# Group matrix and channel places built on GpSimd, two packs on ScalarE's queue, and fillers in groups of 7, 3 and 1

## The diff under test

- `same` and `member` are no longer loaded or multiplied. GpSimd fills a 96 x 96 tile with ones and makes from it, by three selections over partition and column index, the one-hot places (`places`), a half-open band (`below`) and the group matrix (`same`). VectorE sums `places` over the groups into `member`.
- The loads of `spread` and `member`, the matmul `group_matrix` and the copy `copy_same` are gone.
- The early pack is the first transfer of ScalarE's queue, the next pack the second; it was the third of SyncE's queue, where the late pack moves up one place.
- GpSimd clears `kx1` and the tail of `p1` after the first inverse roots instead of before.
- Fillers: 8 before and 6 between the first gathers become 7 before, 3 between and 1 behind.

```diff
@@ sync
-            sp.dma_start(packed["next_s"][:, :], next_).then_inc(next_in, 16)
@@ gpsimd
             pool.memset(zero[:, :], 0.0).then_inc(pool_fills, 1)
+
+            pool.memset(ones_s[:, :], 1.0).then_inc(ones_done, 1)
+            pool.wait_ge(ones_done, 1)
+            pool.affine_select(places[:, :, :].rearrange("p j g -> p (j g)"), ones_s[:, :], [[-1, PER_GROUP], [-PER_GROUP, GROUPS]], ALU.is_equal, 0.0, base=0, channel_multiplier=1).then_inc(places_done, 1)
+            pool.affine_select(below[:, :, :].rearrange("p g j -> p (g j)"), ones_s[:, :], [[-PER_GROUP, GROUPS], [0, PER_GROUP]], ALU.is_ge, 0.0, base=0, channel_multiplier=1).then_inc(places_done, 1)
+            pool.wait_ge(places_done, 2)
+            pool.affine_select(same[0:C, :, :].rearrange("p g j -> p (g j)"), below[:, :, :].rearrange("p g j -> p (g j)"), [[PER_GROUP, GROUPS], [0, PER_GROUP]], ALU.is_ge, 0.0, base=PER_GROUP - 1, channel_multiplier=-1).then_inc(same_done, 1)
             for i in range(MINE):
                 pool.memset(top0[i][:, :, :], 0.0).then_inc(pool_fills, 1)
             pool.memset(vx0[:, :, :, :, :], 0.0).then_inc(pool_fills, 1)
+            pool.wait_ge(pool_fills, SMALL)
+            inverse_root(0, 0)
+            inverse_root(0, 1)
+            pool.wait_ge(xhat[0][1], 1)
             for i in range(MINE):
                 pool.memset(kx1[i][:, :, :, :], 0.0).then_inc(pool_fills, 1)
             for i in range(MINE):
                 pool.memset(p1[i][:, :, :, KEYS:SLOT], 0.0).then_inc(pool_fills, 1)
-            pool.wait_ge(pool_fills, SMALL)
-            inverse_root(0, 0)
-            inverse_root(0, 1)
-            pool.wait_ge(xhat[0][1], 1)
@@ scalar
-            def copy_same():
-                act.wait_ge(same_full, 1)
-                act.activation(same[0:C, :, :].rearrange("p g j -> p (g j)"), scores[0:C, 0, 0:C], ACT.Copy).then_inc(same_done, 1)
-
-            act.dma_start(const["spread"][0:GROUPS, :], late[0:GROUPS, columns(LATE)[0]["spread"]]).then_inc(spread_in, 16)
-            ident = columns(NEXT)[0]["ident"].start
-            act.dma_start(member[:, :], next_[0:PER_GROUP, ident:ident + PER_GROUP].unsqueeze(0).broadcast_to([GROUPS, PER_GROUP, PER_GROUP]), allow_slow_non_contiguous=True).then_inc(member_in, 16)
             act.dma_start(packed["early_s"][:, :], early).then_inc(early_in, 16)
+            act.dma_start(packed["next_s"][:, :], next_).then_inc(next_in, 16)
             load_table()
-            copy_same()
@@ vector
+            def places_sum():
+                dve.wait_ge(places_done, 1)
+                dve.tensor_reduce(member[:, :], places[:, :, :], AX.X, ALU.add).then_inc(member_done, 1)
-                dve.wait_ge(member_in, 16)
+                dve.wait_ge(member_done, 1)
+            places_sum()
             stats(0, 0)
@@ tensor
-            def group_matrix():
-
-                pe.wait_ge(spread_in, 16)
-                mm(scores[0:C, 0, 0:C], const["spread"][0:GROUPS, :], const["spread"][0:GROUPS, :]).then_inc(same_full, 1)
-
-            keep_awake(8, turned[1])
-            group_matrix()
+            keep_awake(7, turned[1])
             gather_stats(0, 0)
-            keep_awake(6, turned[1])
+            keep_awake(3, turned[1])
             gather_stats(0, 1)
+            keep_awake(1, turned[1])
             project_k0(0)
```

More of the change, by code:

```diff
@@ L90, in program @@
         member = sb("member", [C, PER_GROUP])
+        ones_s = sb("ones_s", [C, PER_GROUP * GROUPS])
+        places = sb("places", [C, PER_GROUP, GROUPS])
+        below = sb("below", [C, GROUPS, PER_GROUP])
         heads3 = sb("heads3", [128, IN0])
@@ L129, in program @@
         work = [works[:, n, :] for n in range(2)]
-        spread_in, member_in, early_in, next_in, late_in, near_in = (sem(n) for n in ("spread_in", "member_in", "early_in", "next_in", "late_in", "near_in"))
-        same_full, same_done, last_turned, band_done, bias_in, heads_done, wqk_done = (sem(n) for n in ("same_full", "same_done", "last_turned", "band_done", "bias_in", "heads_done", "wqk_done"))
+        early_in, next_in, late_in, near_in = (sem(n) for n in ("early_in", "next_in", "late_in", "near_in"))
+        ones_done, places_done, same_done, member_done, last_turned, band_done, bias_in, heads_done, wqk_done = (sem(n) for n in ("ones_done", "places_done", "same_done", "member_done", "last_turned", "band_done", "bias_in", "heads_done", "wqk_done"))
         x_in = [sem(f"x_in_{i}") for i in range(MINE)]
```

## The program it belongs to

```python
x = x + _L0_conv_ref(_gn(x), ...)   # 12 heads of 8, attention inside windows of 8 x 8
x = x + _L1_conv_ref(_gn(x), ...)   # 8 heads of 16, attention over the 3 x 3 neighbours

def _gn(v, G=32, eps=1e-05):
    B_, C_, H_, W_ = v.shape
    g = v.reshape(B_, G, C_ // G, H_, W_)
    m = jnp.mean(g, axis=(2, 3, 4), keepdims=True)
    s = jnp.var(g, axis=(2, 3, 4), keepdims=True)
    return ((g - m) / jnp.sqrt(s + eps)).reshape(v.shape)
```

## Where the time went without the edit

| what | us |
|---|---|
| time, median of 3 runs | 48.37 |
| the profiled execution's own time | 48.39 |
| its span on the slowest core (core 0) | 46.5 |
| spans of cores 0 to 7 | 46.5, 46.2, 44.5, 44.3, 46.3, 46.3, 45.9, 44.4 |
| TensorE busy on core 0 | 40.7 (87%) |
| VectorE, ScalarE, GpSimd busy | 24.4, 17.4, 10.9 |
| share of the chain of waits: TensorE, VectorE, transfers | 65%, 17%, 8% |
| the early pack (98 KB): issued at, median from issue to landing | 1.88, 3.8 |
| the next pack (162 KB): issued at, median from issue to landing | 1.64, 3.6 |

### Profiler output for the unedited kernel

How to read it: one execution, slowest core, us unless ns; L and a number is a source line. 1 busy time by engine, 2 the same in 40 slices (tenths; PEclk the granted TensorE clock), 3 DMA queues, 4 the chain that set the end, 5 groups by cost and what they waited for, 6 DMA issues and landing times.

```text
span 46.5 us, 1890 instructions; the slowest of 8 cores (44.3 to 46.5 us)
## 1 busy us (share of the span) xinstructions
PE 40.7 (87%) x809; PEld 27.5 (59%) x809; DVE 24.4 (52%) x65; ACT 17.4 (37%) x40; POOL 10.9 (23%) x38
## 2 busy tenths in 40 slices
PE   3999599987999999999999999999799994898800
PEld 1333325834688957986989454697468873574400
DVE  2950164366883620852033828395814799949510
ACT  0084230002398086003393053209973149532200
POOL 5990040222991000000000493406600000000000
PEclk9999999999999999999999999999999999999999
DMA  0496812222000000000000000000000000000122
GB/s 0 89 152 99 243 40 22 23 25 13 0 0 0 14 0 0 14 0 0 0 14 0 0 7 0 0 14 0 0 0 14 0 0 0 0 14 0 36 63 71
DMA packets 2567, 1.12 MB, mean 24 GB/s; under 512 B 1792, under 2 KB 2560, under 8 KB 2560
## 3 DMA queue, kind: packets, MB, share of 16 engines
q1 hardware_dynamic: 2256, 0.90, 10.4%
q10 hardware_dynamic: 304, 0.11, 1.5%
HBM read 0.82 MB, written 0.20 MB: 22 GB/s over the span
## 4 chain that ended last, share of the span: by engine, by line
PE 65%; DVE 17%; DMA 8%; issue 2%; ACTq 1%
PE turned L569 25%; PE scores L569 24%; PE work L569 12%; DMA member<-in_next 8%; DVE less L489 4%; DVE top L487 4%; DVE kx L448 2%; DVE att L502 2%; DVE vx L473 1%; DVE inv L500 1%; PE turned L748 1%; PE work L777 1%; ACTq L369 1%; PE scores L668 1%; DVE y L510 1%
## 5 line engine op out<-in xcount | busy, mean ns | idle before, releaser
L569 PE MATMUL turned<-const-bfloat16-1.0 128*128 128x512 bf16 x18 | 7.8, 573 | 0.8 <-PEq L905 0.8
L239 POOL TENSOR_TENSOR mv<-mv,power 96x1 f32<-96x1 f32 x4 | 2.2, 547 | 17.8 <-DVE mv L422 17.8
L569 PE MATMUL scores<-kx,q 32*32 32x120 f32 (+1 forms) x192 | 5.5, 289 | 0.5 <-DVE kx L448 0.5
L468 DVE TENSOR_REDUCE top<-scores 128x6 f32<-128x384 f32 x8 | 4.0, 554 | 3.0 <-PE scores L569 3.0
L569 PEld LDWEIGHTS scores<-kx,q 32*32 32x32 f32 (+1 forms) x192 | 3.6, 112 | 1.9 <-ACT q L292 1.0
L569 PEld LDWEIGHTS turned<-const-bfloat16-1.0 128*128 128x128 bf16 x18 | 2.3, 137 | 3.9 <-issue 3.7
L487 DVE TENSOR_REDUCE top<-scores 128x8 f32<-128x480 f32 x4 | 2.6, 655 | 1.8 <-PE scores L569 1.8
L245 POOL COPY halo<-xh 96x60 f32<-96x60 f32 x16 | 2.9, 233 | 2.3 <-DVE xh L435 2.3
L748 PE MATMUL turned<-next_s,p 128*128 128x128 f32 x16 | 2.5, 281 | 0.8 <-ACT p L354 0.7
L354 ACT ACTIVATE p<-less 128x480 f32<-128x480 f32 x4 | 2.4, 599 | 2.2 <-DVE less L489 2.1
L292 ACT ACTIVATE q<-work 128x256 f32<-128x256 f32 x2 | 0.8, 384 | 5.8 <-PE work L569 5.8
(11 more groups left out here) (113 smaller groups left out, 72.8 us busy)
## 6 DMA issues: line engine op xcount, KB each, us to landing
late_s<-in_late SPq DMA_DIRECT2D x1, 241.0 KB, 4.5
xin<-in_x SPq DMA_DIRECT2D x2, 96.0 KB, 2.1
out_dram<-y SPq DMA_DIRECT2D x2, 96.0 KB, 1.7
next_s<-in_next SPq DMA_DIRECT2D x1, 162.0 KB, 3.6
early_s<-in_early ACTq DMA_DIRECT2D x1, 98.0 KB, 3.8
near<-in_hot SPq DMA_DIRECT2D x4, 16.0 KB, 2.2
near<-in_pen SPq DMA_DIRECT2D x4, 7.5 KB, 2.2
late_s<-in_late ACTq DMA_DIRECT2D x1, 12.0 KB, 2.3
```

Of the source, the lines that this page charges most:

```text
L239: pool.tensor_tensor(mv[layer][i][:, 2:3], mv[layer][i][:, 1:2], power[:, :], ALU.pow).then_inc(rstd[layer][i], 1)
L468: dve.tensor_reduce(top0[i][:, :, at:at + 2 * SPOT + 1:SPOT], scores[:, g, 0:2 * HALF0].rearrange("p (a h k) -> p a h k", a=2, h=IN0), AX. ...
L569: return pe.matmul(out_, lhsT, rhs, start=start, stop=stop)
```

## On the chip

Slower: a run takes 7.2% more time than it did.

The changed kernel takes 51.88 us (median of four, 51.52 to 52.74) against 48.34: 1.072 times as long, 95% interval 1.065 to 1.079. The forecast was 46.3 us.

What follows compares the result with a forecast made beforehand. The start was taken to bound the kernel, and TensorE's clock the start. Moving the first key projection from 8.49 to 6.4, minus 2.1 us, gave 46.3 us against 48.34, between 45.5 and 47.3.

Steps and rivals of the forecast that it cites:

- the sum's close: First key projection, slowest core: its start moves from 8.49 to 6.4, minus 2.1 us, with nothing later taking it back.
- its way to slower: Projections and scores: fewer fillers keep one core's clock low until about 13 us, some 3 us more, 49.2; slower 0.06.
- Selections on GpSimd: Kernel start: a selection of 96 columns takes 0.2 to 0.5 us, so both tiles are there before 3 us.
- The first gather at about 3.9: First image's statistics: with both tiles there before 3 us, the gather runs at about 3.9 us.
- The early pack's weights: Ahead of the first projection: pack issued 1.1 us sooner, lands at about 4.6, weights ready before TensorE is free.
- The first projection at about 6.4: After the second gather: TensorE, past three fillers, the gather and one filler, is free at about 6.4 instead of 8.49.

## Review

### Why the prediction was wrong

The main cause is TensorE's clock. With the fillers (matmuls whose result is not used) cut from 8 and 6 to 7, 3 and 1, some cores run at 1.2 GHz until about 20 us, because they do not rise in time or rise and fall again, and the kernel ends with its slowest core. The same key projection takes 1.19 us on such a core and 0.67 on one at 2.4 GHz. The changed kernel takes 51.88 us; with the fillers of before and all else of the change kept it takes 47.59, and the kernel before with those fillers alone goes from 48.32 to 52.79. The fillers cost some 4.3 us in the changed kernel; the rest gains about 0.7.

The step that failed was the sum's close: "8.49 to 6.4, minus 2.1 us, with nothing further on that would take it back." That sum took the fillers as delay only and priced at nothing what they do for the clock. The forecast did name the loss, as its way to slower: one core's clock stays low until 13 us, at a cost of 3 us and a time of 49.2, with a chance of 0.06. The mechanism was right, its chance far too small, and it was undersized. The low clock lasted until about 20 us, and two cores that started the first key projection within 0.04 us of each other (6.51 and 6.55) ended 5.9 us apart (43.8 and 49.7). What decides which cores are late is in part open: the run of fillers ahead of the first gather matters most, and why one core rises and another with the same rows does not is not shown.

Point by point:

- Selections on GpSimd: forecast at 0.2 to 0.5 us each with both tiles ready before 3 us. They took 0.28, 0.54 and 0.54, a little over at the upper end, and `member` was summed by 2.93. Right in what mattered.
- The first gather at about 3.9: it started at 4.26 on core 2 and 4.77 on core 0. The sum took the first image's landing over from the old trace. In the new one the statistics start at 3.41 and 3.92 on these two cores instead of 2.90, but on cores 4 and 6 at 3.23 and 3.22 against 3.18 and 3.17. The image's transfer on core 0 took 3.1 us, beside an early and a next pack that are issued sooner. That this is why it lands later was not isolated by a run.
- After that slip TensorE, done with seven fillers, paused 0.27 us (core 2) to 0.77 us (core 0) ahead of the gather. The pause is not what makes a core late by itself: core 4 had none and stayed low until about 20 us (span 49.8), while core 2 rose (43.8). The number of fillers in that place does count. With two more fillers in that place, and no other edit, none of 48 core spans reached 47 us and the kernel took 47.9. With three more behind the second gather it took 52.3, and with six between the gathers and none behind, 52.0.
- The early pack's weights: forecast ready before the projection; they were laid out from 4.11 us on core 0, well ahead of it. Right.
- The first projection at about 6.4: 6.51 on core 2, 7.02 on core 0. On core 0 that is 1.5 us sooner than before, and the gain was gone within the next stage.
- Several cores, one metric: before, the old trace had two groups of cores, around 46 and around 44.4, that ran the same program and differed in when the clock rose. The forecast read this but reckoned along the slowest core alone. It should have asked what becomes of the worst of eight draws when the stretch that raises the clock gets thinner. With 7 fillers before, 3 between and 4 behind the first gathers only 3 of 32 core spans were long, yet three of four executions were.

The Trainium skill's page "TensorE: Matmul & The Clock Gate", section "Part 1: The HAM clock gate (the "warmup" mystery)", says that the hardware watches how busy TensorE is in a window that "doesn't reset when your kernel starts", so that the moment of the rise differs from run to run, by about half a microsecond. The trace agrees that it differs, but by far more: two cores in the same program and the same execution, with rows equal within 0.05 us up to 6 us, rose at about 6.3 and about 20 us. The same section of the Trainium skill puts the cost of the ramp below 1% of a typical kernel's span. Here the measurement decides otherwise: 5.9 us of 43.8 is 13%.

With enough fillers the gain is 0.4 to 0.7 us and not the 1.5 to 2 at the first projection. The cores that rise in time mostly have spans of 43.6 to 45.1, but in most executions at least one core ends at 45.7 to 46.1. Where the fillers were 8, 6 and 0 or 9, 3 and 1 (before, between, behind), the profile shows that core's granted clock falling to 0.50 at 18.0 or 17.5 us for some 3 us. In the three executions with eight or nine fillers ahead in which no core's span passed 45.1 us, the kernel took 46.49, 46.83 and 46.97 us, close to the 46.3 of the forecast. So the fall near 18 us is a second place where the clock takes the gain back; no run tried to mend it.

### What to carry to other kernels

Matmuls that only keep TensorE busy are not idle time to be trimmed: ask which stretch of the program raises the clock, and what happens to the core with the worst timing when it gets shorter. In this kernel one or two fillers more ahead of the first wait helped where three more behind it did not. And where the slowest of several cores counts, look at every core of every execution: a loss on 3 of 32 core spans gave a median 4 us above the kernel before (52.28 against 48.32).

### What was not expected of the hardware

- Being busy did not bring the clock up, or back. Core 4 of the changed kernel was busy for 7.36 of the 7.44 us from 0.86 to 8.3, with eleven fillers of 512 columns among its matmuls, and the scores that followed still took 1.59 us against 0.91 on core 2. Core 5 of the changed kernel was busy for 10.43 of the 10.50 us from 9.0 to 19.5, with small float32 matmuls, and stayed low; the rise came about 20 us, where three bfloat16 fillers of 256 columns stand. Core 3 likewise had 12.13 busy of the 12.60 us from 7.2 to 19.8 at a granted clock of 0.50.
- The clock can rise and fall within the first 8 us: on core 3 it was high for its fillers at 4.72 and 0.50 from about 7.2 to 20.8. It had stood idle for no more than 0.62 us at a time before it fell.
- The granted clock in the profile is not always what the matmuls ran at: cores 0, 4 and 5 list 1.00 for the whole span, with the same matmuls at 1.19 us that take 0.67 on core 2.
- The same transfer, the first of its queue, landed at different times on different cores: the first image's statistics started at 3.92 us on core 0 and 3.22 on core 6. Before, with the packs issued later, core 0 had them at 2.90 and core 6 at 3.17; the cause was not isolated.
